# A transformer block with split fp32 matmuls: weight slices and softmax division handled in later slots, and a prologue put in another order

## The edit

Five slot constants are larger: the division of a group stands 13 slots behind its evacuation and not 10, its high and low parts follow at 14 and 15, a slice of wo is gated 5 slots after its load and not 3, and the slices are loaded 9 slots apart and not 7. In the prologue the modulation weights are loaded ahead of the qkv weights; the sine table is turned in the other PSUM pair after the modulation columns; the high part of the q weights comes after the modulation rows on ScalarE and their low part after two modulated tiles on VectorE; and TensorE awaits the low parts inside the first projection.

```diff
-RECIP_AFTER, LOAD_AFTER, DIVIDE_AFTER, HIGH_AFTER, LOW_AFTER = 3, 6, 10, 11, 12
-WO_IN, WO_GATE, WO_STEP = (3, GP * NS + 3), 3, 7
+RECIP_AFTER, LOAD_AFTER, DIVIDE_AFTER, HIGH_AFTER, LOW_AFTER = 3, 6, 13, 14, 15
+WO_IN, WO_GATE, WO_STEP = (3, GP * NS + 3), 5, 9
@@ SyncE
             load_x(3)
+            sp.dma_start(wmod_sb[:, :], wmod_a[:, :]).then_inc(wmod_in, 16)
             for w in range(3):
                 seg = slice(w * NF * D, (w + 1) * NF * D)
                 sp.dma_start(wqkv_st[:, seg], wqkv[:, seg]).then_inc(wqkv_in[w], 16)
-                if w == 0:
-                    sp.dma_start(wmod_sb[:, :], wmod_a[:, :]).then_inc(wmod_in, 16)
@@ TensorE, project_qk(k)
                 for ww, a in ((wqkv_hi, h1_hi), (wqkv_lo, h1_hi), (wqkv_hi, h1_lo)):
+                    if k == 0 and n == NF:
+                        pe.wait_ge(wqkv_lo_done, 1)
+                    if k == 0 and n == 2 * NF:
+                        pe.wait_ge(lo_done, 2)
+                        pe.wait_ge(lv_done, 2)
@@ TensorE, prologue
                 transpose_xn(i)
-            pe.wait_ge(table_out, 1)
-            turn_table(sin_x, wide[0])
             mod_row_sums(1)
             pe.wait_ge(sel_done, 1)
             mod_columns(1)
-            pe.wait_ge(table_out, 2)
+            pe.wait_ge(mod_done, 1)
+            turn_table(sin_x, wide[1])
+            pe.wait_ge(table_out, 1)
             pe.wait_ge(wqkv_hi_done, 1)
-            pe.wait_ge(wqkv_lo_done, 1)
             for st in range(NST):
                 c, r = divmod(st, 4)
                 if r == 0:
                     pe.wait_ge(hi_done, 4 * (c + 1))
-                    pe.wait_ge(lo_done, low_by_pool(4 * c + 3) if c else 2)
-                    if c == 0:
-                        pe.wait_ge(lv_done, 2)
+                    after(pe, lo_done, c and low_by_pool(4 * c + 3))
...
                 if st in (1, 4):
+                    pe.wait_ge(table_out, 2)
                     pe.wait_ge(mod_done, 1 + (st == 4))
@@ ScalarE
-                nc.scalar.activation((cos_t, sin_t)[w][:, :], wide[0][:, :], ACT.Copy).then_inc(table_out, 1)
-
-            std_of(0, 1)
-            std_of(1, 2)
+                nc.scalar.activation((cos_t, sin_t)[w][:, :], wide[w][:, :], ACT.Copy).then_inc(table_out, 1)
+
+            for i in range(4):
+                std_of(i % 2, i + 1)
+            take_table(0)
+            take_rows(1)
             high_w(0)
-            std_of(0, 3)
-            std_of(1, 4)
-            take_table(0)
-            take_table(1)
-            take_rows(1)
...
             high_h(3)
+            take_table(1)
             high_w(1)
@@ VectorE
             norm1(3)
-            low_w(0)
             dve.wait_ge(mod_mm, 1)
...
             modulate_v(3)
+            low_w(0)
             low_v(1)
```

## What the kernel has to compute

```python
mod = (_silu(L0_c) @ L0_wmod).reshape(L0_c.shape[0], 6, 1, -1)
sa, ca, ga, sb, cb, gb = (mod[:, 0], mod[:, 1], mod[:, 2], mod[:, 3], mod[:, 4], mod[:, 5])
ga = (2 * (ga >= 0) - 1) * jnp.maximum(jnp.abs(ga), 0.25)
gb = (2 * (gb >= 0) - 1) * jnp.maximum(jnp.abs(gb), 0.25)
h = _layernorm(x, axis=-1) * (1 + ca) + sa
x = x + ga * _L0_attn_ref(h, L0_attn_wq, L0_attn_wk, L0_attn_wv, L0_attn_wo)   # rope, causal softmax
h = _layernorm(x, axis=-1) * (1 + cb) + sb
x = x + gb * _L0_ffn_ref(h, L0_ffn_w_gate, L0_ffn_w_up, L0_ffn_w_down)         # silu(gate) * up, down
return x
```

## Baseline

| what | value |
|---|---|
| time, median of 3 runs | 1119.8 us (1116.14 to 1122.65) |
| profiled execution | 1119.61 us, span 1117.9 us, granted clock 0.977 |
| PE (TensorE matmul) busy | 1068.5 us, 96% |
| DVE (VectorE) busy | 499.0 us, 45% |
| ACT (ScalarE) busy | 373.2 us, 33% |
| POOL (GpSimd) busy | 414.6 us, 37% |
| PE busy, 0 to 31 us | 13.13 us of 31 |
| PE busy, 255 to 270 us | 11.62 us of 15 |
| PE busy, 420 to 440 us | 16.55 us of 20 |
| PE busy, 475 to 535 us | 54.48 us of 60 |
| PE busy, 589 to 1118 us | 523.12 us of 529 |

### Its profile

The page is one execution under the profiler, slowest core; times in us unless marked ns, Lnnn a source line. Parts: engine busy times, 40 slices in busy tenths (PEclk is TensorE's granted clock), DMA queues, the critical chain, the costliest instruction groups (busy, mean ns, idle before and its releaser), DMA issues.

```text
span 1117.9 us, 13984 instructions
## 1 busy us (share of the span) xinstructions
PE 1068.5 (96%) x4977; PEld 763.5 (68%) x4977; DVE 499.0 (45%) x1178; ACT 373.2 (33%) x696; POOL 414.6 (37%) x323
## 2 busy tenths in 40 slices
PE   4899998998999998998999999999999999999998
PEld 3678786444444544442778888888888888888886
DVE  4756673765766765760572222222222222222222
ACT  4533423454555554555475111111111111111110
POOL 1334433233223343223247543444254344425310
PEclk9899999898999998999999999999999999999999
DMA  8364545543544633523401010100101010010013
GB/s 338 106 207 115 177 137 180 121 101 88 132 98 99 141 96 86 121 51 104 156 1 57 1 57 1 57 0 0 56 0 56 0 56 0 0 57 1 1 38 113
DMA packets 33493, 89.58 MB, mean 80 GB/s; under 512 B 8208, under 2 KB 8992, under 8 KB 28448
## 3 DMA queue, kind: packets, MB, share of 16 engines
q1 hardware_dynamic: 27760, 61.10, 17.1%
q10 hardware_dynamic: 5680, 27.79, 10.6%
HBM read 63.18 MB, written 21.11 MB: 75 GB/s over the span
## 4 chain that ended last, share of the span: by engine, by line
PE 83%; DMA 7%; ACT 2%; DVE 2%; POOL 2%; SPq 2%; issue 1%; ACTq 0%; DVEq 0%; POOLq 0%
PE wide L727 31%; PE bank L741 16%; PE bank L584 11%; PE wide L508 7%; PE wide L561 6%; PE bank L538 4%; PE bank L524 3%; PE wide L538 2%; DMA wo_st<-wo_dram 2%; PE bank L692 2%; DMA o_rec<-rec_scr 2%; DMA o_cols<-x_cols 1%; DMA qk_scr<-roped_lo 1%; DMA dens<-x_cols 1%; DMA wqkv_st<-wqkv_dram 1%
## 5 line engine op out<-in xcount | busy, mean ns | idle before, releaser
L880 ACT ACTIVATE probs<-wide 128x512 f32<-128x512 f32 x288 | 156.8, 594 | 105.5 <-PE wide L561 104.3
L1390 POOL TENSOR_TENSOR hid_lo<-hidden,hid_hi 128x1024 fp32r<-128x1024 f32 x32 | 76.8, 2399 | 285.8 <-ACT hid_hi L960 285.8
L1204 DVE TENSOR_TENSOR hidden<-wide,hidden 128x512 f32<-128x512 f32 x64 | 44.2, 691 | 302.9 <-PE wide L727 288.2
L584 PE MATMUL bank<-probs,v_all 128*33 128x512 f32 (+3 forms) x768 | 158.7, 516 | 6.6 <-POOL probs L1287 6.6
L956 ACT ACTIVATE hidden<-wide 128x512 f32<-128x512 f32 x64 | 38.2, 598 | 339.5 <-PE wide L727 335.4
L727 PE MATMUL wide<-h_hi,w_gu_hi 128*128 128x512 f32 x512 | 137.2, 390 | 0.3 <-ACT hidden L956 0.3
L727 PE MATMUL wide<-h_hi,w_gu_lo 128*128 128x512 f32 x512 | 136.9, 389 | 0.0
L727 PE MATMUL wide<-h_lo,w_gu_hi 128*128 128x512 f32 x512 | 136.9, 389 | 0.0
L561 PE MATMUL wide<-qk 98*128 98x512 f32 (+3 forms) x384 | 120.5, 370 | 10.7 <-ACT probs L880 9.1
L1210 DVE TENSOR_TENSOR x_res<-bank,x_res 128x512 f32<-128x512 f32 x128 | 88.5, 692 | 85.6 <-PE bank L741 85.6
L1287 POOL TENSOR_SCALAR_AFFINE_SELECT probs<-probs 128x512 f32<-128x512 f32 (+1 forms) x80 | 44.0, 550 | 184.9 <-ACT probs L880 184.5
(11 more groups left out here) (135 smaller groups left out, 1476.8 us busy)
## 6 DMA issues: line engine op xcount, KB each, us to landing
qk<-qk_scr ACTq DMA_DIRECT2D x45, 512.0 KB, 7.4
wffn_st<-wffn_dram SPq DMA_DIRECT2D x8, 1536.0 KB, 6.2
qk_scr<-roped_hi SPq DMA_DIRECT2D x32, 256.0 KB
qk_scr<-roped_lo SPq DMA_DIRECT2D x32, 256.0 KB
x_t<-x_dram SPq DMA_DIRECT2D x16, 256.0 KB, 6.3
wmod_sb<-wmod_b_dram SPq DMA_DIRECT2D x2, 2048.0 KB, 9.4
o_cols<-x_cols SPq DMA_DIRECT2D x64, 64.0 KB, 2.1
o_rec<-rec_scr SPq DMA_DIRECT2D x16, 256.0 KB
```

What stands on the lines that cost most here:

```text
L584: inst = nc.tensor.matmul(bank[half][64 * u:64 * u + DH + 1, q:q + width], v_all[:, v0:v0 + DH + 1], probs[slot % NPB][:, u * TC + c:u * T ...
L880: nc.scalar.activation(probs[slot % NPB][:, u * TC:(u + 1) * TC], exp_bank[n % NW], ACT.Exp).then_inc(exp_done, 1)
L1204: nc.vector.tensor_tensor(hidden[:, seg], wide[1][:, seg], hidden[:, seg], ALU.mult).then_inc(gated, 1)
L1390: pool.tensor_tensor(hid_lo[p][:, :], hidden[:, :], hid_hi[p][:, :].bitcast(F32), ALU.subtract).then_inc(hid_lo_done, 1)
```

## Expected

The prediction took TensorE, busy 96% of the span, as the bound, with gains only where it stands still: 1119.8 - 4.3 (start) - 12 (attention) = 1103.5 us, between 1098 and 1111.

## Measured

Change in run time: -2.6%.

The changed kernel takes 1089.14 us (median of 6 runs, 1087.6 to 1095.97). The kernel before has a median of 1121.12 us in the same comparison, but one of its 6 runs took 5458.83 us; the median of the other five is 1119.8 us. The ratio, without that run, is 0.9735, 95% interval 0.9699 to 0.9771. The profiled execution has a span of 1088.9 us at a granted clock of 0.990, against 1117.9 us at 0.977 before.

What follows compares the result with a forecast made beforehand.

Steps and rivals of the forecast that it cites:

- the mechanism in the attention: Attention: GpSimd, stuck on wo slices or gathered outputs, cannot mask; ScalarE sits behind the division; TensorE waits 9.1 and 6.6 us.
- cover nearly all: Attention: two slots more for the slice (4.8 us) and three for the division (5 us) cover nearly all excess waiting.
- The feared new collisions on GpSimd: Attention: later wo and division work meets maskings, eight losses of about 3 us, giving 1127 us; slower by over 0.5%: 0.02.
- that term: Attention: of 15.7 us TensorE waits for exponentials and masked probabilities, 12 us are recovered.
- nothing later pulls the gain of the prologue back: After the start: the 4.3 us gain stays, since the feed-forward is one unbroken run of matmuls.
- The count for the start itself: Start, first projection's 7.09 us wait: 3 us for weight high part and sine turn, 1.3 us for low part; 4.3 us.
- terms that add up: Attention: slots for the slice, 4.8 us, and for the division, 5 us, both counted towards the 12 us recovered.

## Afterwards

### Why the prediction was wrong

The main cause of the outcome: the slot constants take TensorE's stalls out of the attention, and each long stall had cost its length and more, in matmuls at half clock behind it. Over the same 1500 matmuls of the attention, TensorE's idle time fell from 16.35 to 0.90 us and its busy time from 318.05 to 305.00 us; together 28.5 of the 29.0 us between the two spans. With the constants alone the kernel took 1091.8 us against 1119.0 us. About 2.4 of the 13.05 us of busy time lie ahead of the first stall, in a slow stretch near 200 us whose length differs between traces with no edit to explain it; that part may be luck of the traced execution.

Right was the mechanism in the attention: side work that waits for a DMA in a queue served in order holds up the mask or the exponential behind it. That two slots more for a slice and three for the division "cover nearly all" came true, but not by the sum that was given for it. A slot of an undisturbed pair lasts 2.2 us (19.5 us over 9) and not 2.4, and the loads themselves became shorter, from a median of 9.0 us (at most 12.0) to 5.0 us (at most 5.8) between issue and landing. The new spacing of the loads, of which the prediction makes nothing, may have part of the credit; how much isn't shown, since gating and spacing were only moved together. TensorE's waits for exponentials and masked probabilities (9.1 and 6.6 us) went to nothing, and GpSimd's 27.0 us of waiting for slices of wo with them. The feared new collisions on GpSimd, by which the later side work would make the masks late, did not come: pairs in which gating, division and split fall together last 19.5 to 19.7 us.

Wrong was the size of that term. I took 12 of the 15.7 us of waits as recovered, and the clock at nothing. The idle time recovered was 15.5 us, and TensorE's busy time fell by another 13.0 us, with the clock over that stretch at 0.99 and not 0.95; this was left out altogether. The evidence was in the profile before: the stretches with stalls from 255 to 270 and from 420 to 440 us have granted clocks of 0.94 and 0.88, and the sum made no use of them. A pair that stalled 3.4 us was 6.0 us longer than its neighbours. With stalls of 2.8 and 4.4 us put into the changed kernel, pairs grew by 5.4 and 7.5 us at a clock of 0.86 and 0.87, while 0.7 and 1.8 us cost 0.8 and 1.8 us at clock 1.00. So a wait can cost about twice its length, and a table of waits by their sum hides this; the longest wait of each row is to be read too. The length alone doesn't give the price, though. In the attentions of all traces, the slow stretch near 200 us left aside, every wait of 2.8 us or more was followed by a stretch at half clock and none of 1.2 us or less was; between them it went either way (1.37, 1.75, 1.81 and 2.39 us with one, 1.77 and 2.05 us without). Nor did the longer wait cost more: in the kernel before, the half-clock stretch was 10.2 us behind the wait of 3.25 us and 3.4 us behind that of 4.68 us. What decides it is open.

Not borne out was that nothing later pulls the gain of the prologue back. The count for the start itself held: 4.3 us forecast, 4.2 us measured at the first projection (26.68 against 30.87 us). But 3.5 us were left at the end of the projection, and 0.3 us some 11 us later, behind a wait of 3.04 us where the kernel before waits 1.47 us and behind matmuls at half clock. These two traces are at one end: over seven traces, the three with the new prologue reach the attention 1.7 us earlier on average than the four with the old one, where their first projections start 4.1 us earlier, and the traces of one prologue differ by 1.8 and 2.7 us among themselves. With the prologue alone the ratio was 0.9990 (0.9954 to 1.0027), which shows no gain and doesn't exclude 4.3 us. Whether it gives something beside the new constants is not settled: with both the ratio is 0.9735 (0.9699 to 0.9771), with the constants alone 0.9776 (0.9724 to 0.9828), and the intervals overlap. The single traces point to nothing, 1088.9 us with it and 1087.3 us without.

I had also treated slices and division as terms that add up. They do not: the division alone gave 9.6 us (1109.4 us), the slices alone 5.3 us (1113.7 us), both 27.2 us. Moving only the division sent the same late slice down the other route, through the division to ScalarE, and TensorE then stood 5.67 us in one piece, with a pair of 28.3 us. Moving only the slices let GpSimd reach the division earlier than its data, and waits for exponentials rose to 13.6 us. A chain of two late inputs is open only when both are given time. Shorter stalls were no way out either: with the slices alone moved, waits of 1.37, 1.81 and 2.39 us each still had 3.4 us at half clock behind them.

### What to carry to other kernels

Side work that depends on a DMA goes into an in-order queue only so many slots behind its load that the DMA has landed, for all such inputs of that queue at once; freeing one of them alone moves the stall. Here the time from issue to landing went with what was loaded beside it, so the place of such loads against the large ones is chosen together with the distance. Price a stall of a bound TensorE from the stretch around it, by the length of the pair or the tile against an undisturbed neighbour, and not by the idle time in the table of waits. And a lead won in a prologue is not counted until it has been followed through the next hand-over between stages, in more than one trace.

### What the runs showed of the hardware

- In the attentions of seven traces, from 205 us on, waits of TensorE up to 1.2 us left its granted clock at 1.00, and behind every wait of 2.8 us or more (2.8, 3.4 and 4.4 us among them) it was at 0.50 (1.2 GHz). In between the same length did both: waits of 1.77 and 2.05 us left it at 1.00, waits of 1.37, 1.75, 1.81 and 2.39 us did not. It can also fall after the matmuls have begun again: the wait of 1.75 us ended at 396.25 us, and the clock was at 0.91 over 397 to 398 us and at 0.50 from there to 401 us.
- The low clock stays for a while after the matmuls have begun again, and not in proportion to the wait: 5.6 us in the kernel before behind the wait of 3.38 us (269.3 to 275.0 us), and about 8.5 us behind the one of 3.25 us that ends at 437.06 us (the stretch from 444 to 446 us has a mean clock of 0.60, so 0.50 until 445.6). That difference is that between the 6.0 and the 7.7 us that the two pairs lost.
- The clock also halves without a long wait. Near 200 us in the kernel before it stood at 0.50 from 198 to 205 us with TensorE busy all the time; in the run with the slot constants alone it did not fall there, and in the other traces the slow stretch differs in length. This is some us of difference between executions that no edit explains, and single traces of these kernels should not be compared more finely than that.
- Over 23 executions of the kernel before, the longest (span 1127.2 us) had the lowest clock, 0.974, and the shortest (1111.1 us) the highest, 0.987.
- A load of 256 KB, issued at most 2.9 us behind the first of three loads of 512 KB, took 6.4 to 12.0 us from issue to landing in six cases of the kernel before and 5.6 us in one of the changed kernel. The nine that were issued 1.2 us ahead of such loads or 10 us and more behind them took 3.3 to 5.8 us.
